# Recommendation tower: the last tile's gram products in pairs of PSUM banks, with its layer products and copies in another order

## The diff under test

Only the last tile (t = 15) is changed. The gram matmuls are issued as 8 pairs of 4 matmuls, each pair over two PSUM banks (the three gram banks, `ps_late` as the fourth, and the two banks of `ps_t` are used in rotation); a copy now takes 32 partitions x 2 banks, so ScalarE and VectorE each make 16 copies of 32x224 in place of 32 of 32x112 by each. Of the 27 products, 18 (11 before) come ahead of the first gram matmul, 2 (6 before) among the gram matmuls and 7 (10 before) behind them. Layer 2 of tile 14 moves from ahead of the gram matmuls to behind the products, into the free `ps_acc` bank, and VectorE's layer 3 of tile 14 behind the packing. Each of the three column chunks of tile 15 is turned and multiplied in a slightly different order. In the tail, `h1` is turned into two banks and copied by ScalarE (left half) and VectorE (right half); layer 2 goes into a third bank in which a product of a row of ones with b2 was started, so that VectorE's add of b2 is left out.

```diff
--- before.py
+++ after.py
@@ -45,6 +45,9 @@
     QB = 2
     UNITS = Q // QB
     BANKS = 3
+
+    PAIRS = UNITS // 2
+    HALF = H1 // 2
 
     ctx = ExitStack()
     with ctx:
@@ -80,6 +83,7 @@
         idx = sb("idx", [P, TILES, NF], i32)
         idx_first = sb("idx_first", [P, NF], i32)
         y = sb("y", [P, TILES])
+        ones = sb("ones", [1, P])
 
 
         g_raw = g_buf[:, 0:Q * XW].rearrange("p (q n) -> p q n", n=XW)
@@ -89,8 +93,9 @@
 
         ps_t = ps("ps_t", [P, 2, GF * P])
         ps_acc = ps("ps_acc", [P, 2, H1])
-        ps_gram = ps("ps_gram", [P, BANKS, 512])
-        ps_late = ps("ps_late", [P, 512])
+
+        ps_gram = ps("ps_gram", [P, BANKS + 1, 512])
+        ps_late = ps_gram[:, BANKS, :]
 
         s_ids = sem("s_ids")
         s_ids_first = sem("s_ids_first")
@@ -121,6 +126,7 @@
         s_h1 = sem("s_h1")
         s_h1_t = sem("s_h1_t")
         s_h1_out = sem("s_h1_out")
+        s_h1_right_out = sem("s_h1_right_out")
         s_l2 = sem("s_l2")
         s_h2 = sem("s_h2")
         s_y = sem("s_y")
@@ -147,6 +153,19 @@
             bank = (UNITS * t + k) % BANKS
             source = ps_gram[rows, bank, 0:QB * NJ * XW].rearrange("p (q n) -> p q n", q=QB)
             return g_raw[rows, k * QB:(k + 1) * QB, :], source[:, :, j * XW:(j + 1) * XW]
+
+        def pair_banks(p):
+
+
+            return (ps_gram[:, 0:2, :], ps_gram[:, 2:4, :], ps_t[:, :, :])[p % 3]
+
+        def raw_pair(p, j):
+
+            rows = slice(j * Q, (j + 1) * Q)
+            target = g_raw[rows, p * 2 * QB:(p + 1) * 2 * QB, :].rearrange(
+                "p (b q) n -> p b q n", b=2)
+            source = pair_banks(p)[rows, :, 0:QB * NJ * XW].rearrange("p b (q n) -> p b q n", q=QB)
+            return target, source[:, :, :, j * XW:(j + 1) * XW]
 
         block = ctx.enter_context(nc.Block())
 
@@ -257,6 +276,27 @@
                         gram_weights(q), gram_stream(q), start=True, stop=True)
                 last.then_inc(s_gram, 1)
 
+            def gram_pair(t, p):
+                if p == 0:
+                    pe.wait_ge(s_emb_lo, NG * t + NG)
+                    pe.wait_ge(s_act_raw, UNITS // 2 * t)
+                    pe.wait_ge(s_dve_raw, UNITS // 2 * t)
+                if p == 1:
+                    pe.wait_ge(s_h1_out, t)
+                if p >= 3:
+
+                    m = p - 3
+                    if m % 2 == 0:
+                        pe.wait_ge(s_act_raw, UNITS // 2 * t + m // 2 + 1)
+                    else:
+                        pe.wait_ge(s_dve_raw, UNITS // 2 * t + m // 2 + 1)
+                for i in range(2 * QB):
+                    q = p * 2 * QB + i
+                    c = i % QB * NJ * XW
+                    last = pe.matmul(pair_banks(p)[:, i // QB, c:c + NJ * XW], gram_weights(q),
+                                     gram_stream(q), start=True, stop=True)
+                last.then_inc(s_gram, 1)
+
             def turn_chunk(n, out):
                 c, k = COL_CHUNKS[n]
                 turned = out[0:k, :].rearrange("p (q j) -> p j q", j=NJ)
@@ -272,7 +312,7 @@
                 if t > 0:
                     pe.wait_ge(s_h2, t)
                 if t == 0:
-                    pe.wait_ge(s_ones, 1)
+                    pe.wait_ge(s_ones, 2)
                 for n in range(NCC):
                     last = turn_chunk(n, ps_late[:, n * P:(n + 1) * P])
                 last.then_inc(s_cols_t, 1)
@@ -308,6 +348,40 @@
                 for k in range(K2):
                     last = pe.matmul(ps_late[:, 0:H2], h1_t[:, k * P:(k + 1) * P], w_2[:, k, :],
                                      start=(k == 0), stop=(k == K2 - 1))
+                last.then_inc(s_l2, 1)
+
+            def layer_2_aside(t):
+
+                pe.wait_ge(s_h1_out, t + 1)
+                for k in range(K2):
+                    last = pe.matmul(ps_acc[:, t % 2, 0:H2], h1_t[:, k * P:(k + 1) * P],
+                                     w_2[:, k, :], start=(k == 0), stop=(k == K2 - 1))
+                last.then_inc(s_l2, 1)
+
+            def turn_last_h1(t):
+
+                pe.wait_ge(s_h1, t + 1)
+                for k in range(K2 // 2):
+                    last = pe.transpose(ps_late[:, k * P:(k + 1) * P], h1[:, k * P:(k + 1) * P],
+                                        ident[:, :])
+                last.then_inc(s_h1_t, 1)
+                for k in range(K2 // 2, K2):
+                    last = pe.transpose(ps_t[:, 0, k * P - HALF:(k + 1) * P - HALF],
+                                        h1[:, k * P:(k + 1) * P], ident[:, :])
+                last.then_inc(s_h1_t, 1)
+
+            def last_bias():
+                pe.wait_ge(s_const, 32)
+                pe.matmul(ps_t[:, 1, 0:H2], ones[:, :], b2_rows[0:1, :], start=True, stop=False)
+
+            def last_layer_2(t):
+                for k in range(K2):
+                    if k == 0:
+                        pe.wait_ge(s_h1_out, t + 1)
+                    if k == K2 // 2:
+                        pe.wait_ge(s_h1_right_out, 1)
+                    last = pe.matmul(ps_t[:, 1, 0:H2], h1_t[:, k * P:(k + 1) * P], w_2[:, k, :],
+                                     start=False, stop=(k == K2 - 1))
                 last.then_inc(s_l2, 1)
 
 
@@ -360,30 +434,32 @@
             turn_group(t, 2)
             multiply_next(4)
             turn_group(t, 3)
-            multiply_next(3)
+            multiply_next(6)
             turn_group(t, 4)
             multiply_next(2)
             turn_columns(t - 1)
+            multiply_next(2)
+            multiply_columns(t - 1)
             turn_group(t, 5)
-            multiply_columns(t - 1)
             multiply_next(2)
             turn_h1(t - 1)
             turn_group(t, 6)
-            layer_2(t - 1)
-            for k in range(UNITS):
-                if k in (3, 6, 9):
-                    multiply_next(2)
-                gram_unit(t, k)
+            multiply_next(2)
+            for p in range(PAIRS):
+                gram_pair(t, p)
+                if p in (2, 5):
+                    multiply_next(1)
             multiply_next(len(todo))
-            pe.wait_ge(s_h2, t)
+            layer_2_aside(t - 1)
             turn_last_chunk(t, 0)
+            multiply_last_chunk(t, 0)
             turn_last_chunk(t, 1)
-            multiply_last_chunk(t, 0)
+            turn_last_chunk(t, 2)
             multiply_last_chunk(t, 1)
-            turn_last_chunk(t, 2)
             multiply_last_chunk(t, 2)
-            turn_h1(t)
-            layer_2(t)
+            last_bias()
+            turn_last_h1(t)
+            last_layer_2(t)
 
         @block.scalar
         def _(act):
@@ -439,6 +515,20 @@
                     target, source = raw_blocks(t, j, k)
                     last = act.activation(target, source, ACT.Copy)
                 last.then_inc(s_act_raw, 1)
+
+            def take_pair(t, p):
+                act.wait_ge(s_gram, UNITS * t + p + 1)
+                if p == 0:
+                    act.wait_ge(s_turned, t)
+                for j in range(NJ):
+                    target, source = raw_pair(p, j)
+                    last = act.activation(target, source, ACT.Copy)
+                last.then_inc(s_act_raw, 1)
+
+            def take_left_h1(t):
+                act.wait_ge(s_h1_t, t + 1)
+                act.wait_ge(s_l2, t)
+                act.activation(h1_t[:, 0:HALF], ps_late[:, 0:HALF], ACT.Copy).then_inc(s_h1_out, 1)
 
             act.dma_start(b2_rows[:, :], b_top2.partition_broadcast(P)).then_inc(s_const, 16)
             act.dma_start(w3_rows[:, :],
@@ -463,15 +553,15 @@
             for g in range(5):
                 split_group(t, g)
             take_columns(t - 1)
+            relu_h1(t - 1)
             split_group(t, 5)
-            relu_h1(t - 1)
             split_group(t, 6)
             take_h1(t - 1)
-            for k in range(0, UNITS, 2):
-                take_blocks(t, k)
+            for p in range(0, PAIRS, 2):
+                take_pair(t, p)
             take_last_columns(t)
             relu_h1(t)
-            take_h1(t)
+            take_left_h1(t)
 
         @block.vector
         def _(dve):
@@ -497,9 +587,17 @@
                     last = dve.tensor_copy(target, source)
                 last.then_inc(s_dve_raw, 1)
 
+            def take_pair(t, p):
+                dve.wait_ge(s_gram, UNITS * t + p + 1)
+                for j in range(NJ):
+                    target, source = raw_pair(p, j)
+                    last = dve.tensor_copy(target, source)
+                last.then_inc(s_dve_raw, 1)
+
             def turn_blocks(t):
-                dve.wait_ge(s_act_raw, UNITS // 2 * (t + 1))
-                dve.wait_ge(s_dve_raw, UNITS // 2 * (t + 1))
+                takes = UNITS // 2 if t < TILES - 1 else PAIRS // 2
+                dve.wait_ge(s_act_raw, UNITS // 2 * t + takes)
+                dve.wait_ge(s_dve_raw, UNITS // 2 * t + takes)
                 dve.transpose(g_turned.rearrange("p n f -> p (n f)"),
```

(25 more changed lines are left out.)

## The program it belongs to

```python
e = jnp.stack([tbl_f[ids[:, f]] for f in range(27)], axis=1)     # [2048, 27, 128]
gram = jnp.einsum('bfd,bgd->bfg', e, e)                          # per sample 27x27
z = concat([e.reshape(2048, -1), gram[:, triu_i, triu_j]], 1)    # 3456 + 351 columns
h = concat([z, dense_ctx], 1)                                    # + 16 = 3823 columns
h = maximum(h @ W_top1 + b_top1, 0)                              # 3823 x 512
h = maximum(h @ W_top2 + b_top2, 0)                              # 512 x 256
y = h @ W_top3                                                   # 256 x 1
```

## Where the time went without the edit

| what | value |
|---|---|
| median of 3 runs | 589.11 us (588.79 to 590.02) |
| profiled execution | 589.61 us, its span 587.6 us |
| granted TensorE clock, mean | 0.985 |
| busy: PE, VectorE, ScalarE, GpSimd | 534.3, 350.8, 233.5, 413.6 us |
| last tile: last gram matmul ends, first-layer sum complete, layer 2 ends | 567.94, 580.81, 584.84 us |
| VectorE in the last tile: turn of blocks, add of parts, pack of pairs | 3.66, 0.92, 2.39 us, from 569.34 us on |
| relu of h1, its turn by TensorE, layer 2 (last tile) | 0.60, 0.67, 2.01 us |
| ScalarE copy from PSUM, 128x128, 128x256 | 0.28, 0.38 us |
| VectorE add of b2, then relu times w3 with sum (128x256 each) | 0.43, 0.42 us |
| last VectorE instruction of the chain begins | 585.75 us |

### One profiled run, no edit

The page is one execution under the profiler, slowest core; times in us unless marked ns, Lnnn a source line. Parts: engine busy times, 40 slices in busy tenths (PEclk is TensorE's granted clock), DMA queues, the critical chain, the costliest instruction groups (busy, mean ns, idle before and its releaser), DMA issues.

```text
span 587.6 us, 7905 instructions
## 1 busy us (share of the span) xinstructions
PE 534.3 (91%) x2576; PEld 480.6 (82%) x2576; DVE 350.8 (60%) x1165; ACT 233.5 (40%) x717; POOL 413.6 (70%) x438
## 2 busy tenths in 40 slices
PE   0748999999999999999999999999999999998796
PEld 0647888898889888888998889889888988888584
DVE  2654838375673938466483837567493846749182
ACT  2644244351624334261524426162433426153251
POOL 5777777777777777777777777777777777777300
PEclk9988999999999999999999999999999999999889
DMA  7682121122212222122211221112221222122000
GB/s 241 214 264 77 50 55 52 52 55 54 52 52 55 54 53 52 50 55 54 56 51 54 55 54 51 51 54 54 55 53 51 55 54 54 49 51 54 28 0 1
DMA packets 19579, 37.82 MB, mean 64 GB/s; under 512 B 7780, under 2 KB 8804, under 8 KB 19540
## 3 DMA queue, kind: packets, MB, share of 16 engines
q0 software_dynamic: 13824, 28.34, 18.3%
q1 hardware_dynamic: 5428, 8.73, 4.4%
q10 hardware_dynamic: 288, 0.26, 0.2%
HBM read 37.30 MB, written 0.01 MB: 63 GB/s over the span
## 4 chain that ended last, share of the span: by engine, by line
PE 73%; POOL 13%; issue 5%; DVE 4%; DMA 4%; ACT 1%; POOLq 0%; ACTq 0%; DVEq 0%
PE ps_acc L230 17%; PE ps_acc L231 14%; PE ps_acc L232 14%; POOL emb L204 13%; PE ps_gram L255 9%; PE ps_acc L267 7%; PE ps_t L217 6%; PE ps_late L309 4%; DVE g_buf L497 3%; DMA emb<-in_tbl,idx_first 2%; PE ps_late L302 1%; DMA emb<-in_tbl,idx 1%; DMA idx_first<-in_ids 1%; PE ps_late L263 1%; DVE g_buf L503 1%
## 5 line engine op out<-in xcount | busy, mean ns | idle before, releaser
L204 POOL DMA_INDIRECT emb<-in_tbl,idx x405 | 386.1, 953 | 123.4 <-issue 120.7
L230 PE MATMUL ps_acc<-w_hi,emb_x 128*128 128x512 f32 x432 | 202.7, 469 | 1.2 <-DVE emb_x L487 1.2
L497 DVE COPY g_buf<-ps_gram 32x112 f32<-32x112 f32 x512 | 138.5, 270 | 61.8 <-PE ps_gram L255 52.3
L231 PE MATMUL ps_acc<-w_lo,emb_x 128*128 128x512 f32 x432 | 175.1, 405 | 0.0
L232 PE MATMUL ps_acc<-w_hi,emb_x 128*128 128x512 f32 x432 | 174.6, 404 | 0.0
L487 DVE TENSOR_TENSOR emb_x<-ps_t,emb_x 128x512 fp32r<-128x512 f32 (+1 forms) x112 | 74.5, 666 | 155.4 <-ACT emb_x L401 155.4
L440 ACT ACTIVATE g_buf<-ps_gram 32x112 f32<-32x112 f32 x512 | 130.3, 255 | 76.6 <-PE ps_gram L255 71.2
L230 PEld LDWEIGHTS ps_acc<-w_hi,emb_x 128*128 128x128 f32 x432 | 131.1, 303 | 9.5 <-DVE emb_x L487 4.7
L231 PEld LDWEIGHTS ps_acc<-w_lo,emb_x 128*128 128x128 f32 x432 | 134.1, 310 | 3.0
L401 ACT ACTIVATE emb_x<-ps_t 128x512 fp32r<-128x512 f32 (+1 forms) x112 | 63.8, 583 | 178.0 <-PE ps_t L217 177.6
L232 PEld LDWEIGHTS ps_acc<-w_hi,emb_x 128*128 128x128 f32 x432 | 131.7, 305 | 1.0
(11 more groups left out here) (27 smaller groups left out, 129.0 us busy)
## 6 DMA issues: line engine op xcount, KB each, us to landing
g_buf<-in_W_top SPq DMA_DIRECT2D x27, 256.0 KB, 4.2
emb<-in_tbl,idx POOLq DMA_INDIRECT x405, 2.5
w_cols<-in_W_top SPq DMA_DIRECT2D x1, 512.0 KB
w<-in_W_top SPq DMA_DIRECT2D x1, 512.0 KB
emb<-in_tbl,idx_first POOLq DMA_INDIRECT x27, 4.0
w_cols<-in_W_top SPq DMA_DIRECT2D x1, 222.0 KB
idx<-in_ids SPq DMA_DIRECT2D x1, 216.0 KB, 6.1
b_rows<-in_b_top ACTq DMA_DIRECT2D x1, 128.0 KB, 3.7
```

The source lines that it names most:

```text
L204: pool.indirect_dma_start(out=emb[:, f * D:(f + 1) * D], out_offset=None, in_=tables[f], in_offset=bass.IndirectOffsetOnAxis(ap=rows, axis ...
L230: pe.matmul(acc, emb_part(0, f), w_hi[:, f, :], start=(f == 0), stop=False)
L231: pe.matmul(acc, emb_part(0, f), w_lo[:, f, :], start=False, stop=False)
L497: last = dve.tensor_copy(target, source)
```

## Measured

Run time went down by 1.7%.

The changed kernel takes 578.72 us (median of 4 runs, 578.46 to 579.81) against 589.31 us before (588.79 to 590.02): a ratio of 0.9833, 95% interval 0.981 to 0.9856, 10.6 us less. Its profiled execution, the slowest of the four, took 579.81 us with a span of 577.9 us and a granted clock of 0.988.

What follows compares the result with a forecast made beforehand. TensorE was taken to carry the path in the last tile, with stops and a slow clock behind them. Gains 5.3 + 1.3 + 1.0 + 1.5 + 1.0 less 0.7 gave 9.4 us, less 0.4: 580.1 us, 8 in 10 between 577.9 and 583.6.

Steps and rivals of the forecast that it cites:

- three stops ahead of the gram matmuls: Last tile, TensorE: moved products, tile 14's column products and the later layer 2 fill the three stops, about 5.3 us.
- column products at full clock: Last tile, TensorE: tile 14's column products no longer follow a stop, about 1.3 us saved.
- stops among the gram matmuls: Gram phase of the last tile: with wider VectorE copies it loses about 1 us of stops.
- products behind them at full clock: Behind the gram matmuls: the slow stretch that followed their stops goes, about 1.5 us saved.
- tail: End of kernel: b2's add (0.43 us), half of h1's turn (0.33) and part of its copy (0.2) leave, about 1.0 us.
- waits around the column chunks: Added TensorE waits of about 0.3 us for the first chunk and 0.4 for the third, 0.7 us taken off.
- handoffs: A further 0.4 us taken off the 9.4 us sum of the gain.
- The clock: TensorE after long stops: 0.63 and 0.53 of full speed for 4.6 and 3.5 us, costing about 1.7 and 1.6 us.
- Two-bank copies: Gram results: 32x224 copies take about 0.39 us each, so VectorE's share falls from 8.7 to about 6.3 us.
- VectorE would become the path behind the gram matmuls: 7 products and a layer 2 (7 us) cover VectorE's copies, block turn, add and packing (about 2 + 3.7 + 0.9 + 2.4 us).
- the subtraction: Taken off the gain: 0.7 us for new TensorE waits at the chunks and 0.4 us for handoffs.

## Looking back

### Why the prediction was right, and which of its terms were off

The prediction was 580.1 us (577.9 to 583.6); the kernel took 578.72 us, 10.6 us less than before. The direction held, and so did most of the reasons; two steps missed and are named below.

**The main cause** is TensorE's standing still in the last tile, and the slower clock that came with it. Before, TensorE stood 1.86 and 2.59 us for gathered embeddings and 1.07 us for a copy of tile 14's h1, and 0.77 and 0.45 us for copies of gram results. The new order puts three more products into the first stop, two more and tile 14's column products into the second, and two more into the third. With only this front order put back into the changed kernel, 6.9 of the 10.6 us returned: it took 585.58 us, with stops of 1.75, 2.68 and 1.17 us in its trace and the clock at 0.63 (column products of tile 14 4.27 us in place of 2.58). The rest is mainly the copies that read two PSUM banks at once (2.9 us when they alone are taken back) and the shorter tail (0.9 to 1.0 us in the traces).

The stretch from turn 3 to the end of VectorE's last piece shrank by 10.73 us between the two traces:

| term | predicted us | traces us |
|---|---|---|
| three stops ahead of the gram matmuls | 5.3 | 5.52 (1.86 + 2.59 + 1.07) |
| column products at full clock | 1.3 | 1.48 (4.06 - 2.58) |
| turn 5 at full clock | not counted | 0.43 (0.87 - 0.44) |
| stops among the gram matmuls | 1.0 | 1.08 (0.77 + 0.45 - 0.14) |
| products behind them at full clock | 1.5 | 1.5 (ten took 8.74; 7.20 where every stop was filled) |
| tail | 1.0 | 0.90 (4.94 - 4.04) |
| waits around the column chunks | -0.7 | -0.50 (0.69 - 1.19) |
| handoffs | -0.4 | none seen |
| not placed | | 0.3 |

No term holds the gram matmuls themselves, which were busy 5.4 us before and 4.7 us after.

- **Stops ahead of the gram matmuls: right in size, wrong in what fills the third.** TensorE has no idle time ahead of a turn in the changed kernel. But the prediction had the later layer 2 of tile 14 hide the third stop. In the kernel with the old front order layer 2 was later too, and TensorE still stood 1.17 us, for VectorE's split of the last gather group. What fills the stop is the two products that were moved ahead of the gram matmuls. The last gathers now land just in time: the weight load of turn 6 waits 0.2 us for one, so still more work ahead of it would not help.
- **The clock: right, and shown by itself.** The kernel before, with idle matmuls in all these stops, took 586.87 against 589.27 us. Nothing left the path; the clock was 1.00 throughout the last tile and 2.4 us went. The traces differ by more, 3.4 us, which is about what the clock terms of the table add up to (1.48 + 0.43 + 1.5); by the medians the clock is worth 2.4 us. The Trainium skill, page "TensorE: Matmul & The Clock Gate", section "HAM oscillation — how this bites in real kernels", describes work that starts slow after each wait for data; the stretches at 0.63 and 0.53 behind the stops, and their absence with the stops filled, agree. But the waits in the page's example are longer than any stop here, and each of them brings the slow clock back; here stops of 2.59 and of 0.77 + 0.45 us did, and one of 1.86 us did not.
- **Two-bank copies: right in the size of a copy, nearly right in what it is worth.** 0.39 us was forecast and 0.387 us measured. The prediction credited 1.0 us of stops and 1.5 us for the slow clock behind them, 2.5 us. With single banks put back into the changed kernel it took 581.61 us, 2.9 us more, but by another way: the clock stayed at 1.00, and TensorE stood 2.1 us among the gram matmuls, where the new order leaves only two products, and lost about 0.25 us more behind each of five stops. In the old order the copies are worth about as much: with only the front order put back the kernel was still 3.5 us faster than the kernel before, of which the tail has 1.0 us; the other 2.5 us are the copies together with the later layer 2 and the order of the chunks, which no run takes apart. The Trainium skill, page "Perfetto Trace Analysis", section "Optimizing Scalar/DVE Operations", says that each instruction has a fixed overhead and that larger ones help a saturated engine; here 112 more elements cost 117 ns on VectorE (270 to 387) and 95 ns on ScalarE (255 to 350), so by an estimate from these two sizes about 153 and 160 ns of a copy do not depend on its size.
- **VectorE would become the path behind the gram matmuls: right.** It carries the chain from 557.17 to 567.57 us. The waits were 0.50 us ahead of the first chunk and 0.43 and 0.26 us for chunk copies; the prediction said 0.3 and 0.4 us. Its terms for VectorE add up to 9.0 us against 7 us of cover; the wait stays small because the first chunk needs only the first six packs, 0.8 of the 2.4 us.
- **The other step that missed: the subtraction.** The forecast took off 0.7 us for waits around the chunks, without seeing that the kernel before already had 0.69 us of such waits (0.32 + 0.37), so that only 0.50 us was added; it took off 0.4 us for handoffs that did not come; and it left out that turn 5 ran slow too (0.43 us). These make 1.0 us of the 1.4 us between the forecast time and the result.
- **The tail: right.** 1.0 us forecast, 0.90 us in the traces; with the old tail put back the stretch behind the first-layer sum was 5.00 us in place of 4.04. Half of the turn of h1 gave 0.22 us, not the 0.33 forecast.

### What to carry to other kernels

Where an engine that carries the path stands still for a transfer or a copy, first ask which later work of its own is already possible, and move that into the stop; on TensorE count the clock behind the stop as well, which was worth 2.4 us here with the stops themselves unchanged. When filler is moved to an earlier stop, the later stop that it used to fill opens: with single banks TensorE stood 2.1 us among the gram matmuls of the new order, against 1.2 us in the old one, and the two-bank copies, which close it, were worth 2.9 us. When a stop is put down to one releaser, look at what lands just after it: the third stop here had two, 0.10 us apart, and moving the work that waited for the first alone did not close it. When sizing waits that a new order creates, take off those that the old one had in the same place.

### What the runs showed of the hardware

Slow stretches of the clock are not tied to one stop. With the second gather stop filled and the first left open, the clock fell behind the first (0.68 and 0.82 over 6.7 us), where the kernel before ran at 1.00 after a stop of about the same length (1.86 and 1.99 us), and once in the tail (0.55 over 3.8 us), behind two stops of 0.69 us that bring no slow stretch in the kernel before: layer 2 took 3.67 in place of 2.01 us. Of the 31 runs of the kernel before that were made beside the experiments, 7 lie between 586.14 and 587.19 us and 24 between 588.12 and 590.73 us; the ten with all stops filled lie between 585.71 and 587.54 us. That slow stretches move or are missing from execution to execution would explain the two groups, but only one execution of each kernel was traced, so this stays open.

A gram matmul behind a stop costs TensorE more than the idle time: two took 0.48 us on the chain behind a stop and 0.23 us behind a product, at a clock of 1.00 both times.

A VectorE or ScalarE copy of 32 partitions that reads two PSUM banks in one instruction takes 387 or 350 ns for 224 elements, the same whether the banks were those of the gram products or of the turns.
